# Routing a batch inside the next batch's attention, with the gate as extra columns of two projections

## The chip, the core and the metric

The kernel runs on one core of one Trainium2 chip. The metric is the device time of one execution in microseconds (us), lower is better. Each execution is one launch; the weights and the input lie in HBM at its start, the output at its end.

## The reference, cut to what matters

Eight images of 3x96x96 and eight texts of 512x192 become eight sequences of 768 rows of 192. After a long-convolution block comes a transformer block with a mixture of experts:

```python
h = layernorm(h); x = h                         # the block's own input
qkv = ln(x, ln1_g, ln1_b) @ qkv_w               # 12 heads of 16
x = x + softmax(q @ k.T / 4) @ v @ proj_w + proj_b
h2 = ln(x, ln2_g, ln2_b)
logits = h2 @ gate_w + gate_b                   # 8 experts
wts, sel = top_k(logits, 2); wts = softmax(wts)
for e in range(8):                              # HIDDEN 768
    res += cw[:, e] * (gelu(h2 @ w1[e] + b1[e]) @ w2[e] + b2[e])
out = h_resid + x + res
```

All is fp32. There are 6144 rows, 48 tiles of 128 rows (`NT`), six tiles (`TB`) per batch, and 12288 pairs of row and expert.

## The kernel before

The program is a row of phases, each a block in which the five engines run their own instruction streams and wait for each other's semaphores. Between blocks all engines meet; GpSimd drains its queue first. The phases are embedding, projections, convolution, output mix, attention, routing, experts.

The residual `h_resid` (the tile `H`), the transformer's input and running value `X` (`x_proj_then_x`), a third big buffer `GY` (`gate_then_w2`) and a fourth, `XS` (`short_then_w1`), stay in SBUF from phase to phase and change their content. In attention `GY` holds values, weights of the softmax and the bf16 parts; `XS` holds queries and keys. In the experts `GY` holds the second expert weights W2 and `XS` the first, W1.

**Output mix** (`mix_out_phase`) makes `H` tile by tile on TensorE, adds it on VectorE (line 666), and normalises it into `X`; GpSimd makes the reciprocal roots with a power operation (`rsqrt_on_pool`, line 161).

**Attention** (`attention_phase`) runs batch by batch. A batch has 36 micro-steps (`M_ALL`); in each, TensorE does four exp scores (line 1043, bf16 split in parts), four plain scores 17 micro-steps ahead (line 1034) and the weighted values of the step before (line 1054). VectorE takes the row maxima of the plain scores from three PSUM banks in turn (line 1301); ScalarE takes the exponentials (line 1216). The order is written out by hand: next to these, in bank 7, run the preparation jobs of the next batch (`prep_job`: transposes, values, queries and keys, micro-steps 1 to 13) and a table `B6` of jobs for this one: maxima turned and split (`m0` to `m2`), output turned and divided (`o..`), and `tail0` to `tail6`, which project the output of the batch before and add it to `X` (line 1348). `STAT_AT` places the row statistics of the new `X`. GpSimd makes the low bf16 parts (line 954) and places the values (line 965); SP moves queries and keys through HBM. After the last batch a short loop projects its output, and the statistics become `core.rstd` for all tiles.

**Routing** (`route_phase`) starts when attention has ended. GpSimd adds `X` to `H` (line 1510), SP writes `H` to the HBM tensor `total`, loads W1 and W2 and the biases. VectorE normalises each tile (line 1592), TensorE transposes it, ScalarE applies the affine, TensorE makes the gate sums. For each quarter of the tiles VectorE then runs a chain of small operations, each waiting for the one before (lines 1640 to 1679: two maxima with their places, the softmax weights, the place of each row in its expert's list), with a matmul for the counts. Then it copies each normalised row twice (line 1597), and GpSimd scatters 128 rows at a time into the HBM tensor `slot_x` (line 1522, 96 times). At the end VectorE makes the tables of tiles and experts, and GpSimd fills up the last tile of each expert with 8 more scatters (line 1527).

**Experts** (`expert_phase`) takes 104 tiles of slots, two at a time; GpSimd adds each result to `total` with an accumulating scatter (line 1822), one waiting for the other. At the end `total` is copied to the output.

Of the kernel before, what the change touches and what calls it, by code (L numbers as in the profile page):

```python
# [13 lines left out]
F32 = mybir.dt.float32  # L14
BF16 = mybir.dt.bfloat16
# [6 lines left out]
P = 128  # L22
# [57 lines left out]
def shape_tables():  # L80
# [16 lines left out]
    for d in range(N_IMG):  # L97
# [14 lines left out]
        "before": np.triu(np.ones((P, P), f32), 1),  # L112
    }
# [7 lines left out]
class Core:  # L121


    def __init__(self, nc, a, out, ctx):
# [5 lines left out]
        self.H = sb("h_resid", [P, NT * D])  # L130
        self.XA = sb("x_proj_then_x", [P, NT * D])
        self.GY = sb("gate_then_w2", [P, NT * D])
# [15 lines left out]
        self.b2 = sb("expert_b2", [P, E, D])  # L148
# [3 lines left out]
        self.W2 = self.GY[:, :].rearrange("p (e j n) -> p e j n", e=E, j=KH)  # L152
# [426 lines left out]
def mix_out_phase(core):  # L579
# [3 lines left out]
    with ExitStack() as ctx:  # L583
# [5 lines left out]

        w_out = sb("w_out", [HALF + 1, 2, D])  # L590
        yt = sb("y_tile", [P, 2, D])
# [9 lines left out]
        with nc.Block() as block:  # L601
            @block.sync
            def _(sp):
                sp.dma_start(w_out[0:HALF, :, :], a["w_out"].rearrange("(c k) n -> k c n", c=2)).then_inc(w_ready, 16)
                sp.dma_start(w_out[HALF:HALF + 1, 1, :], a["b_out"].rearrange("(a c) -> a c", a=1)).then_inc(w_ready, 16)

            @block.gpsimd
            def _(pool):
                nc.gpsimd.memset(sT[HALF:HALF + 1, :, :, :], 1.0).then_inc(ones, 1)
                pool.wait_ge(ones, 1)  # L610
                with pool.Fori(0, B - 1) as b:
                    pool.wait_ge(var_set, b + 1)
                    nc.gpsimd.tensor_tensor(rstd[:, :], var[:, :], core.powers[:, 0:TB], ALU.pow).then_inc(rstd_set, 1)
# [7 lines left out]
            def _(act):  # L621
                for u in range(2):
                    nc.scalar.activation(yt[:, u, :], core.GY[:, col(u, D)], ACT.Copy).then_inc(yt_set, 1)
                with act.Fori(1, NP) as i:
                    for u in range(2):
                        act.wait_ge(t_ready, i * 2 + (u - 1))
                        nc.scalar.activation(yt[:, u, :], core.GY[:, col(i * 2 + u, D)], ACT.Copy).then_inc(yt_set, 1)

            @block.tensor
            def _(pe):  # L630
# [21 lines left out]
                pair(NP - 1, True)  # L652

# [89 lines left out]
def attention_phase(core):  # L743
# [13 lines left out]
    with ExitStack() as ctx:  # L757
# [3 lines left out]
        def sem(name):  # L761
# [7 lines left out]
        VN = core.GY[:, at:at + TB * D].rearrange("p (i c) -> p i c", i=TB)  # L769
        at += TB * D  # L770
# [5 lines left out]
        ov = core.GY[:, at:at + 2 * QH].rearrange("p (u t) -> p u t", u=2)  # L776

        qkv_w = sb("qkv_w", [HALF, 2, 3 * D])
        proj_w = sb("proj_w", [HALF + 1, 2, D])
        aff = sb("affine1", [HALF, 2, 4])  # L780
        xn = sb("xn", [P, 2, D])
        hT = sb("hT", [HALF, 2, S])
# [3 lines left out]
        mx = sb("half_max", [P, NG, GH * TB, 2])  # L786
        mxq = sb("score_max", [P, NG, GH * TB])
        nm = sb("minus_max", [GH * TB, 2, P])
        nm_parts = sb("minus_max_parts", [GH * TB, NG, 3, P], BF16)
        rc = sb("recip_denom", [P, HB, GH])  # L790
        one_exp = sb("one_exp", [1, 1])
        O = sb("attn_out", [P, TB, D])
        oT = sb("attn_outT", [HALF + 1, 2, 2, P])
        qk_dram = nc.dram_tensor("qk_parts", (3, 2 * D, S), BF16, kind="Internal").ap()

        w_in, const_set, xn_set = sem("w_in"), sem("const_set"), sem("xn_set")
        prep_ready, prep_free, h_part, r_set, m_part, l_set = (sem(n) for n in ("prep_ready", "prep_free", "h_part", "r_set", "m_part", "l_set"))
        v_set, v_full, aff_in = sem("v_set"), sem("v_full"), sem("aff_in")
        qk_out = [sem(f"qk_out{t}") for t in range(3)]
        turned0, by_act0, by_dve0, made0 = sem("turned0"), sem("by_act0"), sem("by_dve0"), sem("made0")  # L800
        out_turned, out_copied, out_made, out_added = sem("out_turned"), sem("out_copied"), sem("out_made"), sem("out_added")
# [4 lines left out]
        dve_step, var_set, pool_step, rstd_set = sem("dve_step"), sem("var_set"), sem("pool_step"), sem("rstd_set")  # L806
# [14 lines left out]
              16: "o00", 17: "o01", 19: "m2", 20: "o10", 26: "o11", 31: "m0", 33: "o20"}  # L821
        assert len(B6) == 16 and TB == 6
        ORDER = list(B6.values())
        LATE = ["o21"] + [f"tail{j}" for j in range(TB + 1)]
        FIRST = [what for what in ORDER if what not in LATE]
        STAT_AT = 18
# [44 lines left out]
        with nc.Block() as block:  # L871
            @block.sync
            def _(sp):
                sp.dma_start(aff[:, :, :], a["affine"].rearrange("(c k) t -> k c t", c=2)).then_inc(aff_in, 16)
                for c in range(2):
                    for w in range(2):
                        own = qkv_w[:, c, 0:2 * D].rearrange("k (g w n) -> k g w n", g=NG, w=2)[:, :, w, :]
                        sp.dma_start(own, a["qkv_w"][c * HALF:(c + 1) * HALF, w * D:(w + 1) * D].rearrange("k (g n) -> k g n", g=NG)).then_inc(w_in, 16)
                sp.dma_start(qkv_w[:, :, 2 * D:3 * D], a["qkv_w"][:, 2 * D:3 * D].rearrange("(c k) n -> k c n", c=2)).then_inc(w_in, 16)
                sp.dma_start(proj_w[0:HALF, :, :], a["proj_w"].rearrange("(c k) n -> k c n", c=2)).then_inc(w_in, 16)  # L880
                sp.dma_start(proj_w[HALF:HALF + 1, 1, :], a["proj_b"].rearrange("(a c) -> a c", a=1)).then_inc(w_in, 16)

# [28 lines left out]

                parts_out(0, 0)
# [7 lines left out]
                maxima_in(0, 0)  # L920
                for b in range(B - 1):
# [9 lines left out]
                    maxima_in(b, 2)  # L931
                    group_done(b, 1)
# [6 lines left out]
                maxima_in(B - 1, 1)  # L939
                maxima_in(B - 1, 2)  # L940

            @block.gpsimd
            def _(pool):
                pool.wait_ge(xn_set, TB)
                nc.gpsimd.memset(V[:, :, :, HD:HD + 1], 1.0).then_inc(const_set, 1)
                nc.gpsimd.memset(V[:, :, :, HD + 1:32], 0.0).then_inc(const_set, 1)
                pool.wait_ge(const_set, 2)
# [8 lines left out]
                def place_values(nb, before):  # L956


                    pool.wait_ge(v_set, nb * TB + TB)
                    for g in range(NG):  # L960
                        hs = slice(g * GH, (g + 1) * GH)
                        ones = V[:, :, hs, HD:HD + 1].broadcast_to((P, TB, GH, HD))
                        if before is not None:
# [455 lines left out]


def route_phase(core):

# [561 lines left out]
```

## Time and profile before

| | |
|---|---|
| median of 3 runs | 2007.58 us (2007.1 to 2008.5) |
| the profiled execution | 2006.85 us |
| its span, first to last instruction | 2004.6 us |
| mean granted clock of TensorE | 0.903 |
| busy in the span: PE, DVE, ACT, POOL | 1705.2, 1255.3, 893.3, 418.8 us |

PE is TensorE, DVE VectorE, ACT ScalarE, POOL GpSimd, SP the engine that issues most DMAs. Times in the rows are microseconds from the span's start unless marked ns; L1301 is line 1301 of the kernel. An arrow `<-` in square brackets names what ended the idle time before the instruction. The granted clock is a share of TensorE's full 2.4 GHz: 0.50 is its lower level, 1.2 GHz.

### The profile page before, as it was taken

Reading aid. Unit: us, or ns where it says so; the run is one execution under the profiler, and the core shown is the slowest. Engines: PE = TensorE matmul, PEld = TensorE weight load, DVE = VectorE, ACT = ScalarE, POOL = GpSimd, SP = SyncE. Lnnn points to the kernel's source line nnn. Section 1 sums busy time; section 2 is a strip of 40 time slices with the busy share of each in tenths; the row PEclk is TensorE's granted clock in tenths of the full one; section 3 lists DMA queues with packets and bytes.
Section 4 is the critical chain, followed back from the end, with each engine's and each line's share of the span. In section 5 each row is a group of like instructions: output and inputs, shape, how many; then the busy total and the mean of one; then the engine's idle time right before and its main releaser. Section 6 shows DMA issues by size and latency. Waiting matters only on the chain. (4 is left out here: it accounts for less than half of the span.)

```text
span 2004.6 us, 38506 instructions
## 1 busy us (share of the span) xinstructions
PE 1705.2 (85%) x12188; PEld 1153.7 (58%) x12189; DVE 1255.3 (63%) x3301; ACT 893.3 (45%) x2332; POOL 418.8 (21%) x323
## 2 busy tenths in 40 slices
PE   4998897669999999999999999754308999999993
PEld 3776786533444444444443434344307999999993
DVE  4577336958888888787979798165633444444440
ACT  0344112124776767676767677532203333333331
POOL 2000211230101010101010000256551433333332
PEclk7999998867999999999999999955558999999996
DMA  3000871050413223232322221054412333333334
GB/s 106 13 0 0 249 240 34 0 107 12 84 25 77 32 61 49 60 49 60 49 60 46 39 54 21 20 164 148 131 64 48 54 52 51 54 55 50 53 48 110
DMA packets 137599, 131.89 MB, mean 66 GB/s; under 512 B 33478, under 2 KB 133778, under 8 KB 137371
## 3 DMA queue, kind: packets, MB, share of 16 engines
q1 hardware_dynamic: 112202, 102.81, 22.1%
q0 software_dynamic: 19968, 20.57, 6.3%
q10 hardware_dynamic: 5328, 7.24, 1.2%
q8 instruction: 55, 0.90, 0.2%
q14 instruction: 46, 0.37, 0.1%
HBM read 89.60 MB, written 45.24 MB: 67 GB/s over the span
## 5 line engine op out<-in xcount | busy, mean ns | idle before, releaser
L1301 DVE TENSOR_REDUCE half_max<-ps 128x1 f32<-128x384 f32 x1152 | 574.7, 548 | 88.1 <-PE ps L1034 79.7
L1216 ACT ACTIVATE short_then_w<-ps 128x384 f32<-128x384 f32 x768 | 333.4, 494 | 156.4 <-PE ps L1043 155.1
L1034 PE MATMUL ps<-short_then_w 96*128 96x384 bf16 x1152 | 387.0, 338 | 13.0 <-DMA short_then_w<-qk_parts 7.3
L1043 PE MATMUL ps<-short_then_w 99*128 99x384 bf16 x1152 | 375.4, 330 | 3.3 <-ACT short_then_w L1216 2.3
L1894 ACT ACTIVATE hiddenT<-ps,x_proj_then_x 128x128 f32<-128x128 f32 x624 | 167.0, 400 | 293.9 <-PE ps L1857 293.9
L1043 PEld LDWEIGHTS ps<-short_then_w 99*128 99x128 bf16 x1152 | 111.2, 97 | 250.1 <-ACT short_then_w L1216 91.3
L1822 POOL DMA_INDIRECT total<-slot_out,slot_out_at x104 | 169.9, 1634 | 323.0 <-DMA total<-slot_out,slot_out_at 268.7
L1871 PE MATMUL ps<-gate_then_w,hiddenT 128*128 x1248 | 216.5, 330 | 0.0
L1871 PEld LDWEIGHTS ps<-gate_then_w,hiddenT 128*128 128x128 f32 x1248 | 201.4, 190 | 6.2
L1216 ACT ACTIVATE gate_then_w<-ps 128x384 f32<-128x384 f32 x384 | 166.9, 493 | 49.5 <-PE ps L1043 48.3
L1034 PEld LDWEIGHTS ps<-short_then_w 96*128 96x128 bf16 x1152 | 113.2, 98 | 107.8 <-DVE half_max L1301 41.3
L1054 PE MATMUL ps<-short_then_w,gate_then_w 128*32 128x384 f32 x1536 | 164.3, 499 | 6.6 <-ACT gate_then_w L1207 6.2
L1927 DVE TENSOR_TENSOR slot_sum<-ps,expert_b 128x192 f32<-128x192 f32 x104 | 37.2, 358 | 193.0 <-PE ps L1871 193.0
L1851 PE MATMUL ps<-x_hT,x_proj_then_x 128*128 128x128 f32 x1248 | 149.6, 277 | 0.6 <-ACT hiddenT L1894 0.6
L1851 PEld LDWEIGHTS ps<-x_hT,x_proj_then_x 128*128 128x128 f32 x1248 | 145.2, 194 | 0.9 <-issue 0.8
L1913 DVE COPY x_proj_then_x<-short_then_w 128x1158 f32 x104 | 79.5, 766 | 89.5 <-issue 44.9
L954 POOL TENSOR_TENSOR gate_then_w<-qk_rest,gate_then_w 128x768 bf16<-128x768 f32 x21 | 34.6, 1646 | 390.1 <-ACT gate_then_w L1203 390.1
L1522 POOL DMA_INDIRECT slot_x<-send,send_at x96 | 93.8, 977 | 66.6 <-DVE send_at L1601 45.6
L965 POOL TENSOR_TENSOR gate_then_w<-gate_then_w 128x384 f32<-128x384 f32 x24 | 20.7, 867 | 337.3 <-PE ps L1054 317.5
L409 PE MATMUL ps<-w_in,hnT 96*128 96x192 f32 (+1 forms) x288 | 88.6, 389 | 0.0
L410 PE MATMUL ps<-w_in,hnT 97*128 97x192 f32 (+1 forms) x288 | 86.8, 382 | 0.0
L1540 PE MATMUL ps<-ident,r_xn 128*96 128x128 f32 x96 | 31.3, 430 | 63.9 <-DVE r_xn L1592 63.7
(219 smaller groups left out, 2406.7 us busy)
## 6 DMA issues: line engine op xcount, KB each, us to landing
short_then_w<-qk_parts SPq DMA_DIRECT2D x282, 96.0 KB, 3.8
toeplitz<-filt_rows SPq DMA_DIRECT2D x48, 512.0 KB, 5.4
qk_parts<-gate_then_w SPq DMA_DIRECT2D x24, 576.0 KB, 3.0
slot_rows<-slot_x SPq DMA_DIRECT2D x104, 96.0 KB, 1.9
total<-h_resid SPq DMA_DIRECT2D x8, 576.0 KB, 7.5
gate_then_w<-in_w SPq DMA_DIRECT2D x8, 576.0 KB
slot_rows<-slot_x SPq DMA_DIRECT2D x104, 33.0 KB, 1.9
h_resid<-in_txt ACTq DMA_DIRECT2D x8, 384.0 KB, 9.5
```

Of the source, the lines that this page charges most:

```text
L409: nc.tensor.matmul(ps[:, bank + u, at:at + cols], hnT[0:HALF, w, 0, t], w_in[0:HALF, 0, c0:c0 + cols], start=True, stop=False)
L410: mm = nc.tensor.matmul(ps[:, bank + u, at:at + cols], hnT[:, w, 1, t], w_in[:, 1, c0:c0 + cols], start=False, stop=True)
L1034: nc.tensor.matmul(ps[:, k % SB, 0:QH], QS[0:SPLIT, g * GH + h, i * P:(i + 1) * P], KS[0:SPLIT, g * GH + h, half * QH:(half + 1) * QH], st ...
L1043: nc.tensor.matmul(ps[:, SB + c % XB, 0:QH], KS[:, g * GH + h, j * P:(j + 1) * P], QS[:, g * GH + h, half * QH:(half + 1) * QH], start=Tru ...
L1054: mm = nc.tensor.matmul(ps[32 * h:32 * h + 32, VB, 0:QH], V[:, j, g * GH + h, :], PT[M % 3][:, h, :], start=(j == 0), stop=(j == TB - 1))
L1216: nc.scalar.activation(PT[M % 3][:, h, :], ps[:, SB + c % XB, 0:QH], ACT.Exp, scale=HD ** -0.5).then_inc(exp_set, 1)
L1301: nc.vector.tensor_reduce(mx[:, g, k // 2, k % 2:k % 2 + 1], ps[:, k % SB, 0:QH], AX.X, ALU.max).then_inc(mx_set, 1)
L1522: pool.indirect_dma_start(core.slot_x, bass.IndirectOffsetOnAxis(ap=send_at[:, u, k:k + 1], axis=0), send[:, u, k, :], None).then_inc(sent ...
L1822: pool.indirect_dma_start(core.total, bass.IndirectOffsetOnAxis(ap=ys_at[:, u, 0:1], axis=0), ys[:, u, :], None, compute_op=ALU.add).then_ ...
L1851: nc.tensor.matmul(ps[:, 1 + 2 * t + m // 3, m % 3 * P:(m % 3 + 1) * P], w1s[:, v, t, m * P:(m + 1) * P], hT[:, v, t, 0, :], start=(m % 3 ...
L1871: mm = nc.tensor.matmul(ps[:, 5 + t, 0:D], heT[:, v, t, k, :], w, start=(k == 0), stop=(k == KH - 1))
L1894: op = nc.scalar.activation(heT[:, v, t, k, :], ps[:, 1 + 2 * t + k // 3, k % 3 * P:(k % 3 + 1) * P], ACT.Gelu, bias=w1s[:, v, t, HID + QH ...
```

## The change

Routing is no longer a phase. Its parts go to four places.

1. In the **output mix**: the residual of each batch is written to `total` as soon as it is made. The weights of the attention's projections are loaded here. The first layer norm's affine is folded into `qkv_w` (scale into the rows, shift as one more row), so that the affine of each transposed tile in attention becomes a plain copy. The second norm's scale and the centring are folded into the gate's weights, and these are multiplied by the projection: `qkv_w` and `proj_w` get 8 (`E`) more columns. The value projection then gives each row's gate sum of `X`, the output projection that of the attention's result.
2. In **attention of batch b**: the routing of batch b-1. VectorE adds the two gate sums in each tail job. Six operations combine the row statistics and 25 form the chain; `PARTS_AT` sets them one by one behind the maxima of micro-steps 23 to 33. A new job `count` (eight bf16 matmuls, micro-step 29) makes the places within the batch, ScalarE's exponential stands in micro-step 30. GpSimd makes the rows to send in three passes over the whole batch between placing the values of group 0 and those of groups 1 and 2, later issues 12 scatters, and adds `X` to `total` with one accumulating DMA. SP loads one expert's W2 per batch into `H`, which is free.
3. **After the last batch**: the routing of that batch, the tables of tiles, and the fill scatters, in attention's block. SP loads W1 while the last groups end, the last W2, and both biases.
4. `expert_b2` lies in `GY`, W2 in `H`. The expert phase is as before.

The diff's core (left out: semaphore names, tiles, the operations that are only moved, and the whole of `route_phase`, which is removed; its `tile_tables` moves to attention's end):

```diff
 # mix_out_phase
+                sp.dma_start(aff[:, :, :], a["affine"].rearrange("(c k) t -> k c t", c=2)).then_inc(w_in, 16)
...
+                for b in range(B):
+                    sp.wait_ge(h_set, b * TB + (TB + 2))
+                    sp.dma_start(core.total[b * S:(b + 1) * S, :]..., core.H[...]).then_inc(total_in, 16)
+                sp.wait_ge(total_in, 16 * B)
 # ... on ScalarE, after the last tile
+                for c in range(2):
+                    nc.scalar.activation(core.qkv_w[0:HALF, c, 0:3 * D], core.qkv_w[0:HALF, c, 0:3 * D], ACT.Copy, scale=aff[:, c, 0:1])
...
 # attention_phase: the placing of the work
+              16: "o00", 17: "o01", 19: "m2", 20: "o10", 26: "o11", 29: "count", 31: "m0", 33: "o20"}
+        STAT_AT = 17
+        MOMENTS, CHAIN = 6, 25
+        PARTS_AT = {23: (0, 1, 2, 3), 24: (4, 5), 25: (6, 7, 8, 9), 26: (10, 11, 12, 13), 27: (14, 15, 16, 17), 28: (18, 19, 20),
+                    30: (21, 22, 23, 24), 31: (25, 26, 27, 28), 33: (29, 30)}
+        EXP_AT = 30
 # VectorE
                     for q in range(half * 2, half * 2 + 2):
                         maximum(b, t, q)
+                        if q < len(parts):
+                            route_part(routed, parts[q])
+                def chain_part(b, k, bank):
+                    if k == 0:
+                        dve.wait_ge(rstd2_set, b + 1)
+                        op = nc.vector.tensor_tensor(logit[:, :, :], logit[:, :, :], per_expert(rstd2[:, :]), ALU.mult)
+                    else:
+                        dve.wait_ge(chain, done)
+                    if k == 1:
+                        op = nc.vector.tensor_tensor(logit[:, :, :], logit[:, :, :], per_tile(core.gate_bias[:, :]), ALU.add)
+                    elif k in (2, 8):
+                        op = nc.vector.tensor_reduce(top[:, k // 8, :], logit[:, :, :], AX.X, ALU.max)
+                    elif k in (3, 9):
+                        op = nc.vector.tensor_tensor(at_max[:, :, :], logit[:, :, :], per_expert(top[:, k // 8, :]), ALU.is_ge)
...
 # GpSimd
+                def deviation(b):
+                    pool.wait_ge(var2_set, b + 1)
+                    nc.gpsimd.tensor_scalar(rstd2[:, :], var2[:, :], EPS, None, ALU.add).then_inc(pool_step, 1)
+                    pool.wait_ge(pool_step, b + 1)
+                    nc.gpsimd.tensor_tensor(rstd2[:, :], rstd2[:, :], core.powers[:, 0:TB], ALU.pow).then_inc(rstd2_set, 1)
+                def rows_to_send(b):
...
+                    nc.gpsimd.tensor_tensor(rows[0], X[...], mean, ALU.subtract).then_inc(rows_set, 1)
+                    nc.gpsimd.tensor_copy(send[:, :, :, D], ids[...]).then_inc(rows_set, 1)
+                    nc.gpsimd.tensor_tensor(rows[1], rows[0], scale, ALU.mult).then_inc(rows_set, 1)
+                    nc.gpsimd.tensor_tensor(rows[0], rows[0], scale, ALU.mult).then_inc(rows_set, 1)
+                for b in range(B):
+                    if b < B - 1:
+                        low_parts(b + 1)
+                        keep_gate(b + 1)
+                        place_group(b + 1, 0, b)
+                    if b > 0:
+                        deviation(b - 1)
+                        rows_to_send(b - 1)
+                    if b < B - 1:
+                        place_group(b + 1, 1, b)
+                        place_group(b + 1, 2, b)
+                    if b > 0:
+                        send_rows(b - 1)
+                        add_to_total(b - 1)
+                deviation(B - 1)
+                rows_to_send(B - 1)
+                add_to_total(B - 1)
+                send_rows(B - 1)
+                pool.wait_ge(fill_set, 1)
...
-PHASES = (embed_phase, project_phase, conv_phase, mix_out_phase, attention_phase, route_phase, expert_phase)
+PHASES = (embed_phase, project_phase, conv_phase, mix_out_phase, attention_phase, expert_phase)
```

## Rows read from the trace of the kernel before

**Rows 1.** Stages: start:end, length, busy (count) per engine, clock, DMA share, GB/s

```profile
785.00:890.00 105.00, 102.19 (x693) 46.93 (x691) 86.75 (x204) 73.60 (x177) 7.50 (x6) 1.00 0.26 52
...
1299.00:1341.00 42.00, 18.06 (x80) 15.45 (x80) 28.76 (x54) 10.47 (x27) 22.63 (x12) 0.50 0.52 156
1341.00:1493.00 152.00, 50.60 (x226) 43.61 (x224) 80.82 (x351) 28.85 (x74) 101.51 (x104) 0.50 0.43 130
```

**Rows 2.** Waits of 1299 to 1504: us in total, times, longest

```profile
POOL slot_x L1522 <- DVE send_at L1601: 45.6, 27, 19.5
```

**Rows 3.** Timeline, end of the routing: start, us, engine, line, operation

```profile
1491.42 0.96 POOL L1527 DMA_INDIRECT slot_x<-empty_rows,fill_at  x1 [0.31 <-issue]
1503.20 0.35 SPq L1790 DMA_DIRECT2D x_affine<-in_affine  x1
```

**Rows 4.** Instructions of line 1471 (a block's end): ns min/median/max, first and last start

```profile
L1471 POOLq DRAIN  x1: 8551/8551/8551, 1494.4 to 1494.4; - x1
```

**Rows 5.** VectorE's timeline in a middle batch of attention

```profile
848.28 0.20 DVE L1308 CAST minus_max_parts<-minus_max 24x128 bf16<-24x128 f32 x1
848.41 0.54 DVE L1301 TENSOR_REDUCE half_max<-ps 128x1 f32<-128x384 f32 x1
848.88 0.27 DVE L1312 TENSOR_TENSOR minus_max<-minus_max,minus_max_parts 24x128 f32<-24x128 f32 x1
...
870.37 1.95 DVE L1301 TENSOR_REDUCE half_max<-ps 128x1 f32<-128x384 f32 x4 [0.26 <-PE ps L1034]
```

**Rows 6.** TensorE's timeline in the same batch

```profile
862.10 0.85 PE L1054 MATMUL ps<-short_then_w,gate_then_w 128*32 128x384 f32 x8
```

**Rows 7.** GpSimd's timeline in the same batch

```profile
823.92 1.65 POOL L954 TENSOR_TENSOR gate_then_w<-qk_rest,gate_then_w 128x768 bf16<-128x768 f32 x1 [42.12 <-ACT gate_then_w L1203]
...
886.32 0.87 POOL L965 TENSOR_TENSOR gate_then_w<-gate_then_w 128x384 f32<-128x384 f32 x1 [27.14 <-PE ps L1054]
```

**Rows 8.** VectorE's timeline at the batch's end

```profile
886.34 0.96 DVE L1265 TENSOR_SCALAR xn<-x_proj_then_x,ln_mean,rstd 128x192 f32<-128x192 f32 x1
```

**Rows 9.** Instructions of line 1592

```profile
L1592 DVE TENSOR_SCALAR r_xn<-x_proj_then_x,ln_mean,rstd x48: 361/374/2667, 1304.0 to 1436.9; 128x192 f32 x32, 128x192 f32<-128x192 f32 x16
```

**Rows 10.** Instructions of line 1510

```profile
L1510 POOL TENSOR_TENSOR h_resid<-h_resid,x_proj_then_x x8: 2617/2626/2635, 1299.4 to 1317.5; 128x1152 f32<-128x1152 f32 x8
```

**Rows 11.** Instructions of line 1301

```profile
L1301 DVE TENSOR_REDUCE half_max<-ps x1152: 527/548/559, 438.2 to 1249.7; 128x1 f32<-128x384 f32 x192
```

**Rows 12.** Timeline, end of the output mix and start of attention

```profile
392.48 6.16 POOL L161 TENSOR_TENSOR rstd<-rstd,minus_half 128x36 f32<-128x36 f32 x1
393.50 0.37 DVE L692 TENSOR_SCALAR x_proj_then_x<-h_resid,h_mean,h_rstd 128x192 f32<-128x192 f32 x1
...
406.40 2.30 POOL L161 TENSOR_TENSOR rstd<-rstd,minus_half 128x12 f32<-128x12 f32 x1
...
415.72 10.81 PE L993 MATMUL ps<-hT,qkv_w 96*128 96x384 f32 x24 [2.99 <-DMA proj_w<-in_proj_b]
```

**Rows 13.** Timeline, end of attention

```profile
1284.14 0.85 PE L1054 MATMUL ps<-gate_then_w 128*32 128x384 f32 x8 [0.58 <-ACT gate_then_w L1216]
...
1296.24 0.17 DVE L178 SCALAR_TENSOR_TENSOR ln_var<-ln_var,ln_dif 128x6 f32<-128x6 f32 x1
...
1296.82 1.36 POOL L161 TENSOR_TENSOR rstd<-rstd,minus_half 128x6 f32<-128x6 f32 x1
```

**Rows 14.** Timeline, VectorE's chain for a quarter of the tiles

```profile
1329.63 0.25 DVE L1643 TENSOR_REDUCE top<-logit 128x12 f32<-128x96 f32 x1
1329.92 0.26 DVE L1644 TENSOR_TENSOR at_max<-logit,top 128x96 f32<-128x96 f32 x1
```

**Rows 15.** Groups of instructions: count, busy us, mean ns, idle before

```profile
L1822 POOL DMA_INDIRECT total<-slot_out,slot_out_at x104 | 169.9, 1634 | 323.0 <-DMA total<-slot_out,slot_out_at 268.7 <-DVEq L1934 50.6 <-issue 3.8
...
L1017 PE MATMUL ps<-qkv_w,hT 96*128 96x192 f32 x168 | 34.9, 329 | 0.7
...
L1188 ACT ACTIVATE hT<-ps,affine 96x128 f32<-96x128 f32 x84 | 33.3, 447 | 0.3 <-PE ps L1014 0.3
```

More of the change, by code:

```diff
@@ new lines, in attention_phase @@
+        mean2, dif2, var2, rstd2 = (sb("r_" + k, [P, TB]) for k in ("mean", "dif", "var", "rstd"))
+        base, place, chosen = sb("slot_base", [P, E]), sb("place", [P, TB, E]), sb("chosen", [P, TB, E])
+        slot_f = sb("slot_f", [P, TB, TOPK])
+        steps = sb("steps", [P, NSLOT])
+        ids = sb("ids", [P, NT, TOPK])
+        spare, unread = sb("spare", [P, E]), sb("unread", [P, E])
+        empty = sb("empty_row", [P, SLOTW])
+        send = sb("send", [P, TB, TOPK, SLOTW])
+        send_at = sb("send_at", [P, TB, TOPK], U32)
@@ new lines, in attention_phase @@
+        fill_at = sb("fill_at", [P, E], U32)
+        count, tiles, gap, miss, fill_f = (sb(k, [P, E]) for k in ("count", "tiles", "gap", "missing", "fill_f"))
+        ends = sb("ends", [P, 4, E])
+        past_n = sb("past_n", [P, NSLOT])
+        spent = R[:, :, :].rearrange("p a t -> p (a t)")
+        past = spent[:, 0:NSLOT * E].rearrange("p (s e) -> p s e", e=E)
+        full = spent[:, NSLOT * E:NSLOT * E + E * NT].rearrange("p (e n) -> p e n", e=E)
+        before_f = send[:, 0, 0, 0:P]
@@ L1218, in batch @@
                                 read_prep(b + 1, M - PREP_AT)
+                            if h == 1 and not first and M == EXP_AT:
+                                exp_of_difference(b - 1)
                         if M == 0 and not first:
@@ L1319, in maxima, with route_part @@
+                def route_part(b, k):
+                    if k < MOMENTS:
+                        moment_part(b, k)
+                    else:
+                        chain_part(b, k - MOMENTS, 0 if b == B - 1 else JB)
+                def maxima(b, t, half, parts_of=None, routed=None, parts=()):
                     for q in range(half * 2, half * 2 + 2):
@@ L1681, in tile_tables @@
+                made = 0
+                def then(op):
+                    nonlocal made
+                    made += 1
+                    op.then_inc(table_step, 1)
+                    dve.wait_ge(table_step, made)
                 def tile_tables():
+                    then(nc.vector.scalar_tensor_tensor(count[:, :], steps[:, 0:E], -float(NT * P), base[:, :], ALU.mult, ALU.add))
                     each = count[:, :].rearrange("p (e a) -> p e a", a=1).broadcast_to((P, E, NT))
```

640 lines of the change are left out of this document (331 added, 309 removed).

## The prediction, made before the changed kernel ran

> **What bounds the kernel now.** I read the stage table first. It shows that a middle batch of attention is TensorE's: 102 of 105 us busy at the full clock of 2.4 GHz, VectorE 87 beside it. Then comes a stretch of some 200 us, from the end of attention to the experts, in which no engine is near full and the clock is at its lower level, 1.2 GHz: the routing stage [rows 1]. The waits of that stretch say that GpSimd's scatters wait for VectorE's addresses, 45.6 us of it, so the stage is one thread: normalise, gate, route, scatter, a quarter of the batch at a time [rows 2]. The timeline of its end shows the last fill scatter starting at 1491.42 and the experts' first instruction at 1503.20 [rows 3]; between them lies mostly a drain of GpSimd at the block's end, 8.55 us [rows 4]. So the stage ends 1503.2 us into the span, and attention's last row statistics are combined at 1296.24 [rows 13]. The expert stage isn't touched by the change; I leave its 500 us as they are.
>
> Inside attention the DVE timeline matters: in a plain micro-step the four maxima take 1.95 us and VectorE waits 0.26 for TensorE, so a micro-step is 2.21 and VectorE has 0.26 to spare [rows 5]. That slack is small, and the change spends it.
>
> **What goes.** The stage from 1298.7 to 1503.2 goes as a stage. What must still follow the last batch is counted below and set against 1503.2.
>
> **The tail after the last batch.** The row statistics end as before; six gate rows of VectorE in the output loop add some 0.5 us (estimate, six short ones at 0.08). The power op of GpSimd ends 1.94 us after L178 starts, 1296.24 to 1298.18 [rows 13], so with the 0.5 at 1298.7. Then two threads run. GpSimd makes the rows to send: three passes over 128x1152, which the nearest row prices at 2.63 each [rows 10], and a small copy and hand-overs, 0.5: to 1307.1. VectorE does the 25 chain operations, one waiting for the other. For 96 elements such a step is 0.29 (1329.63 to 1329.92) [rows 14]; for 48 I take 0.25, between 0.17 (six elements, [rows 13]) and 0.29. Fourteen of them, then the counting matmuls (eight; eight in a row took 0.85 at full clock [rows 6], so 1.7 at half clock), then ten more; one runs beside the counts.
>
> Whether the two threads hinder each other is the question of this case. Where VectorE's tensor_scalar from SBUF met a GpSimd tensor_tensor, it took 0.96 instead of 0.37 (393.50, the same shape alone), to just past the end of GpSimd's 0.87 (886.34 against 886.32) [rows 7, 8, 12]; in the routing stage the same form took up to 2.67 at a median of 0.37, beside the passes of 2.63 [rows 9, 10]. Operations that read PSUM were not touched: the maximum was 559 ns at most over 1152 [rows 11]. No row shows the form that the chain mostly has, two SBUF inputs, beside such a pass. Its bounds are nothing (as the PSUM readers) and the rest of each pass (as the SBUF readers); it is nearest to the SBUF readers, so I take the block. The power op of GpSimd doesn't block: 0.37 beside its 6.16 us [rows 12].
>
> The Trainium skill (SBUF — State Buffer, section "Who interferes with whom") says of just this form that a VectorE instruction with two SBUF inputs contends with a GpSimd instruction that reads SBUF, and that the later one waits for the whole of the earlier. By that rule the sum comes out at the 1899 below, by the PSUM readers' row at the 1862 of the first rival. Of the two-input form no run here shows it yet; taken for every GpSimd read it doesn't agree with the power op's row.
>
> Blocked, chain steps k0, k1 and k3 each wait for a pass and k3 leaves at 1307.2; ten more are done at 1309.7, the counts at 1311.4, the last ten at 1313.9. GpSimd's added-row DMA for the last batch lies between 1307.1 and 1313.9. Its issue is not in the trace: at least 0.96 (one scatter of 128 rows, [rows 3]), at most 9.8 (six times the 1.63 of an accumulating scatter, [rows 15]); 3 as the value taken, hidden here up to 6.8. Then 12 sends at 1.27 (0.96 and 0.31 of issue, [rows 3]), 15.2, and seven steps of the eight fills, 8.9: the last fill starts at 1338.0. From the last fill to the experts it was 11.78, which stays. Experts start at 1349.8 instead of 1503.2: **-153.4**. Unblocked, the chain ends at 1306.4, GpSimd is free at 1310.1, the last fill starts at 1334.2, experts at 1346.0: -157.2.
> The weights that SP loads here (W1 of the last experts, the last W2, both biases, some 3.5 MB) start at 1285 and at the 130 GB/s of the old stage [rows 1] need 27 us, to 1312; GpSimd's thread covers 26 us more. Without that cover each us later costs one.
>
> **Attention's start.** TensorE waited 2.99 us for the projection weights' DMA, and started at 415.72 [rows 12]. They are now loaded in the output-mix stage; the transposed rows were ready by then, and their affine pass shrinks to a copy: **-2.9** (0 if the ones row of GpSimd is late, which needs over 3 us of a memset).
> In the mix stage the folds come after TensorE's last matmul: four wide and ten narrow fp32 matmuls and seven copies of ScalarE, some 9 us at half clock (estimate, from 0.33 per 192-column pass at full clock [rows 15]), to about 406. VectorE and GpSimd need until 408.7 there, when the last power op ends (406.40 and 2.30) [rows 12]; the residual's DMA to the total is issued in time for that too. **0**; without the cover up to 5.
>
> **A batch of attention.** Per batch 1 to 6, micro-steps 23 to 35 get 31 VectorE operations. One such inserted operation costs 0.13 of VectorE (848.28 to 848.41; the maximum after it 0.47) [rows 5]; at 0.14 they are 4.3. The 13 micro-steps have 13 x 0.26 = 3.4 to spare, of which 0.9 goes to the jobs that are there already: 2.5. The wait for GpSimd's power op, 1.94 against three maxima, adds 0.4. Excess 2.2. TensorE's count, 0.85, falls into the time that VectorE needs to catch up. Eight more columns on 48 passes are 48 x 8 x 329/192 ns = 0.66; ScalarE's affine, two of 0.447 per tile [rows 15], becomes one copy, which saves at most 2.7 of an engine that isn't the bound: I take 0.5. Unblocked: 2.2 + 0.66 - 0.5 = 2.4 a batch.
> Blocked, GpSimd's three passes begin just when the chain does, since the same power op releases both: 8.4 us, in which VectorE can do only three maxima and a reduction, 1.5; it stands 6.9. Behind the standing chain operation are the maxima, and TensorE waits for those to reuse its three score banks: it may run three ahead, 1.4. So 2.2 + 6.9 - 1.4 + 0.2 = 7.9 a batch, **+47.4** for six. Batch 0 has no chain, batch 7 no maxima: together **+1.4** (columns and count).
> GpSimd itself has room: between placing the last values and the next low parts it waited 42.1 us [rows 7], and 12 sends and the added-row DMA need 18.
>
> **Sum.** The profiled execution took 2006.85, its span 2004.6 and 2.25 around it; the median of the runs, 2007.58, is 0.7 more (0.04%). 2006.85 - 153.4 - 2.9 + 47.4 + 1.4 = **1899**.
>
> **Rivals.**
> No block: two-input operations run beside GpSimd's passes. For it: nothing in the trace shows one blocked, and the power op blocks nobody. Against it: every SBUF reader that met a pass was. 2006.85 - 157.2 - 2.9 + 6 x 2.4 + 1.4 = 1862.
> A longer tail: the added-row DMA at 9.8 twice and a drain that grows with the rows sent, 19456 for 13312 (+4). The first of the two follows batch 6's sends: its count is some 11 us before the last weighted values (1284.1, [rows 13]), its chain ends at 1277, the sends at 1292, and 4 us are free until the last power op can start. The second has 6.8. So 6 + 3 + 4 = 13, and 1912 with the block; or SP's loads outlast their cover. For it: 768 rows are described by GpSimd in one go; against it, the drain was no longer for what it did.
> Slower than before: the sends, not overlapping as they do in the routing stage, take so long inside attention that the low parts start late. Free are 42.1 us; to lose the 108 of gain in six batches each must be 18 late, so 12 sends of 4.8 us each. For it: accumulating scatters follow each other at over 4 us in the experts. Against it: there each waits for the one before, here none does, and a plain one took 1.27. Just above that price: 2007 or more.
>
> **Chances.** Block 0.58 (1882 to 1915), no block 0.30 (1848 to 1877), longer tail 0.08 (1912 to 1930), slower 0.02, others 0.02. Range 1850 to 1915: both large cases, with the ends of the small prices. The likeliest alone: 1882 to 1915. A difference of 0.2% (4 us) is about what a measurement here can tell from none. Faster 0.97, same 0.01, slower 0.02.
>
> **What would show it.** Batches of attention 113 us apart instead of 105.4, with VectorE's chain operations of 2 to 2.6 us beside GpSimd's passes near micro-step 25 and TensorE waiting for the maxima there: block. Batches of 107 to 108 with chain operations of 0.2: no block. TensorE's first projection at about 413; the experts' first instruction some 65 us after attention's last weighted values (1284.1 in the old trace), the last of it a drain near 8.5. What would make it wrong: a batch over 116, a drain over 12, or a wait of TensorE for keys and queries, which were never late before.

## The result, and the profile after

The changed kernel takes 1882.4 us in the median (1878.8 to 1883.3, 4 runs) against 2007.9: a ratio of 0.937 (95% interval 0.936 to 0.939), 125.5 us gained where 108 were forecast. The profiled execution took 1883.32, its span 1881.5.

The hold-up of VectorE that the forecast took as the likeliest is there. Timeline of the changed kernel, batch 3, micro-steps 25 and 26, GpSimd and VectorE (start, us, engine, line, operation):

```profile
873.29 1.36 POOL L1127 TENSOR_TENSOR r_rstd<-r_rstd,minus_half 128x6 f32<-128x6 f32 x1
874.64 2.10 POOL L1136 TENSOR_TENSOR send<-x_proj_then_x,r_mean 128x1152 f32<-128x1152 f32 x1
874.69 2.12 DVE L1605 TENSOR_TENSOR logit<-logit,r_rstd 128x48 f32<-128x48 f32 x1 [0.39 <-POOL r_rstd L1127]
...
876.98 2.11 POOL L1141 TENSOR_TENSOR send<-send,r_rstd 128x1152 f32<-128x1152 f32 x1
877.21 1.94 DVE L1609 TENSOR_TENSOR logit<-logit,gate_bias 128x48 f32<-128x48 f32 x1
...
879.16 2.11 POOL L1143 TENSOR_TENSOR send<-send,r_rstd 128x1152 f32<-128x1152 f32 x1
879.54 0.18 DVE L1611 TENSOR_REDUCE top<-logit 128x6 f32<-128x48 f32 x1
...
880.11 1.22 DVE L1613 TENSOR_TENSOR at_max<-logit,top 128x48 f32<-128x48 f32 x1
881.23 0.87 POOL L1114 TENSOR_TENSOR gate_then_values<-gate_then_values 128x384 f32<-128x384 f32 x1
...
881.73 0.44 DVE L1615 SCALAR_TENSOR_TENSOR at_max<-steps,at_max 128x48 f32<-128x48 f32 x1
...
883.13 0.19 DVE L1619 SCALAR_TENSOR_TENSOR pick<-steps,first 128x48 f32<-128x48 f32 x1
```

Read each VectorE line against the GpSimd line above it. An operation on 48 elements takes 0.19 alone (L1619), but 2.12, 1.94, 1.22 and 0.44 when a GpSimd operation is under way, and each time it ends within 0.1 us of that operation's end (874.64 + 2.10 = 876.74, and 874.69 + 2.12 = 876.81). L1611 stands beside the third pass and takes 0.18: it has one input, the others have two. The excess is 5.72 - 4 x 0.19 = 5.0 us. The wait for the power operation is 0.39.

What this does to TensorE: micro-step 25, micro-step 26, and 27 with 28 as stretches (length, busy us and count of TensorE, its weight loads, VectorE, ScalarE, GpSimd, then clock, DMA share, GB/s), and below them a stretch behind the same place in batch 1; then two of the waits of 874 to 884 (us in total, times, longest), and last micro-step 26 of batch 3 in the kernel before:

```profile
872.95:875.50 2.55, 2.27 (x17) 0.88 (x16) 2.16 (x4) 2.02 (x6) 2.47 (x3) 1.00 1.03 168
875.50:883.27 7.77, 4.43 (x20) 1.65 (x19) 7.77 (x14) 2.44 (x6) 6.44 (x5) 0.78 0.44 62
883.27:887.83 4.56, 4.56 (x33) 1.75 (x32) 4.53 (x18) 2.80 (x7) 0.00 (x0) 0.99 0.02 4
...
656.00:660.00 4.00, 4.00 (x18) 1.40 (x17) 3.17 (x12) 1.18 (x3) 0.00 (x0) 0.50 0.00 0
```

```profile
PE ps L1259 <- DVE gate_then_values L1545: 3.3, 2, 1.8
...
DVE logit L1605 <- POOL r_rstd L1127: 0.4, 1, 0.4
```

```profile
861.35:863.89 2.54, 2.54 (x21) 1.22 (x20) 2.28 (x5) 1.97 (x6) 0.00 (x0) 1.00 1.13 143
```

Micro-step 26 took 2.54 before and takes 7.77; TensorE is busy for 4.43 of it and stands for 3.3, waiting for the maxima (L1545) behind the held operations. It also loses its clock there: 0.78 in the mean of the stretch, where it was 1.00, and its work of that micro-step takes 1.9 longer (4.43 for 2.54). In batch 1 the clock stayed at the lower level, 1.2 GHz, for the 4 us behind the hold-up, and that batch took 113.96; batches 2 to 6 took 112.4 (105.4 before).

The maxima that read PSUM are untouched beside the same passes (compare [rows 11]):

```profile
L1545 DVE TENSOR_REDUCE gate_then_values<-ps x1152: 503/547/560, 435.6 to 1291.2; 128x1 f32<-128x384 f32 x192
```

The first of them starts at 435.6 instead of 438.2 [rows 11]: the start of attention gave 2.6 (1.6 to 4.6 in the other runs below, which share that code).

The tail, timeline from the last weighted values to the experts (answers to [rows 3, 13]), and the block's end (answers to [rows 4]):

```profile
1325.47 0.85 PE L1279 MATMUL ps<-gate_then_values 128*32 128x384 f32 x8 [0.58 <-ACT gate_then_values L1460]
...
1330.82 1.62 POOL L1156 DMA_DIRECT2D total<-x_proj_then_x  x1
...
1336.05 0.17 DVE L1584 SCALAR_TENSOR_TENSOR r_var<-r_var,r_dif 128x6 f32<-128x6 f32 x1
...
1336.66 1.36 POOL L1127 TENSOR_TENSOR r_rstd<-r_rstd,minus_half 128x6 f32<-128x6 f32 x1
...
1350.00 1.09 POOL L1151 DMA_INDIRECT slot_x<-send,send_at  x1 [3.87 <-DVEq L1657]
...
1374.41 0.97 POOL L1196 DMA_INDIRECT slot_x<-empty_row,fill_at  x1 [0.30 <-issue]
1381.15 0.34 SPq L1888 DMA_DIRECT2D x_affine<-in_affine  x1
```

```profile
L990 POOLq DRAIN  x1: 3905/3905/3905, 1377.0 to 1377.0; - x1
```

From the last weighted values to the experts 55.7 us pass, where it was 219.1 [rows 3, 13].

The whole, term by term, of the profiled executions: attention's start -2.64; its eight batches from there to the last weighted values +43.98 (889.91 for 845.93); from there to the experts -163.38; the experts themselves -1.05 (500.35 for 501.40, the same code); what lies around the span -0.43. Together -123.5, and 2006.85 - 123.5 = 1883.3.

### The profile page after: what moved, and what is told of

Read it like the earlier page. It is cut to its first block and busy times, and to the rows that moved or that the text cites. A ratio compares the mean times of both kernels' runs of the same rounds, so it can differ in the third digit from the quotient of the medians.

```text
span 1881.5 us, 37290 instructions
## 1 busy us (share of the span) xinstructions
PE 1665.7 (89%) x11976; PEld 1107.2 (59%) x11977; DVE 1229.1 (65%) x3205; ACT 842.8 (45%) x2207; POOL 466.7 (25%) x381
## 5 line engine op out<-in xcount | busy, mean ns | idle before, releaser
L1545 DVE TENSOR_REDUCE gate_then_values<-ps 128x1 f32<-128x384 f32 x1152 | 581.9, 548 | 78.4 <-PE ps L1259 69.8
L1259 PE MATMUL ps<-short_then_w 96*128 96x384 bf16 x1152 | 391.7, 342 | 33.9 <-DVE gate_then_values L1545 25.9
L1969 PE MATMUL ps<-h_resid_then_w,hiddenT 128*128 x1248 | 216.5, 330 | 0.0
L1460 ACT ACTIVATE gate_then_values<-ps 128x384 f32<-128x384 f32 x384 | 168.3, 493 | 82.8 <-PE ps L1268 81.3
L1969 PEld LDWEIGHTS ps<-h_resid_then_w,hiddenT 128*128 128x128 f32 x1248 | 201.4, 190 | 6.2
L1279 PE MATMUL ps<-short_then_w,gate_then_values 128*32 128x384 f32 x1536 | 166.3, 505 | 5.9 <-ACT h_resid_then_w L1451 5.5
L2025 DVE TENSOR_TENSOR slot_sum<-ps,gate_then_values 128x192 f32<-128x192 f32 x104 | 37.2, 358 | 193.2 <-PE ps L1969 193.2
L1105 POOL TENSOR_TENSOR gate_then_values<-qk_rest,gate_then_values 128x768 bf16<-128x768 f32 x21 | 34.5, 1645 | 283.8 <-ACT gate_then_values L1443 283.8
L1955 PE MATMUL ps<-x_hT,x_proj_then_x 64*128 64x128 f32 x1248 | 83.7, 280 | 0.0
L1279 PE MATMUL ps<-gate_then_values 128*32 128x384 f32 x768 | 82.5, 502 | 0.6 <-ACT gate_then_values L1460 0.6
```

The source lines that it names most:

```text
L1259: nc.tensor.matmul(ps[:, k % SB, 0:QH], QS[0:SPLIT, g * GH + h, i * P:(i + 1) * P], KS[0:SPLIT, g * GH + h, half * QH:(half + 1) * QH], st ...
L1279: mm = nc.tensor.matmul(ps[32 * h:32 * h + 32, VB, 0:QH], V[:, j, g * GH + h, :], PT[M % 3][:, h, :], start=(j == 0), stop=(j == TB - 1))
L1460: nc.scalar.activation(PT[M % 3][:, h, :], ps[:, SB + c % XB, 0:QH], ACT.Exp, scale=HD ** -0.5).then_inc(exp_set, 1)
L1545: nc.vector.tensor_reduce(mx[:, g, k // 2, k % 2:k % 2 + 1], ps[:, k % SB, 0:QH], AX.X, ALU.max).then_inc(mx_set, 1)
L1955: mm = nc.tensor.matmul(ps[:, 1 + 2 * t + r, m * P:(m + 1) * P], w1s[rows, v, t, HID + m * P:HID + (m + 1) * P], hT[rows, v, t, 1, :], sta ...
L1969: mm = nc.tensor.matmul(ps[:, 5 + t, 0:D], heT[:, v, t, k, :], w, start=(k == 0), stop=(k == KH - 1))
```

## The experiments

**1. The chain later.** The same instructions; only VectorE's moments, its chain with ScalarE's exponential, the count and the last of the row statistics stand in other micro-steps, the chain behind the passes.

```diff
-B6 = {..., 26: "o11", 29: "count", 31: "m0", 33: "o20"}
+B6 = {..., 26: "o11", 31: "m0", 32: "count", 33: "o20"}
-PARTS_AT = {23: (0, 1, 2, 3), 24: (4, 5), 25: (6, 7, 8, 9), ..., 33: (29, 30)}
-EXP_AT = 30
+PARTS_AT = {22: (0, 1, 2, 3), 23: (4, 5), 28: (6, 7, 8, 9), ..., 35: (29, 30)}
+EXP_AT = 33
-if not first and STAT_AT <= M < STAT_AT + TB:
+if not first and STAT_AT <= M < STAT_AT + TB - 1:
     stat(b, M - STAT_AT)
+if not first and M == STAT_AT + TB - 2:
+    stat(b, TB - 1)
```

> The change, with only the moments, the chain and the count moved: moments at micro-steps 22 and 23, chain from 28 to 35, count at 32, so that GpSimd's three passes (about 6.6 us from micro-step 24 on) are over before VectorE's first chain operation. The same instructions run as before. Theory (the passes hold up VectorE's operations with two SBUF inputs): chain operations take 0.2 us, micro-step 26 falls from 7.8 back to about 2.6, a batch takes about 107.3 instead of 112.4 and batch 1 the same; the whole about 1851. Rival (the price is the added VectorE work and the wait for GpSimd's power operation, which only moves with the chain): a batch stays at 112, the whole at 1883.

Measured: 1854.5 us (ratio 0.924, 0.922 to 0.925). Its timeline, batch 3 (first GpSimd alone, at two batches; then both engines):

```profile
751.57 1.37 POOL L1127 TENSOR_TENSOR r_rstd<-r_rstd,minus_half 128x6 f32<-128x6 f32 x1
859.00 1.36 POOL L1127 TENSOR_TENSOR r_rstd<-r_rstd,minus_half 128x6 f32<-128x6 f32 x1
...
864.87 2.11 POOL L1143 TENSOR_TENSOR send<-send,r_rstd 128x1152 f32<-128x1152 f32 x1
865.49 1.02 DVE L1545 TENSOR_REDUCE gate_then_values<-ps 128x1 f32<-128x384 f32 x2 [0.26 <-PE ps L1259]
...
869.43 0.20 DVE L1605 TENSOR_TENSOR logit<-logit,r_rstd 128x48 f32<-128x48 f32 x1
```

A batch is 107.4 (859.00 - 751.57), batch 1 too (107.25); L1605 takes 0.20. The passes take 2.1 as before. So the place of the passes beside the chain was the price, 5 us a batch and 31 in all, and everything else that was added, VectorE's operations and TensorE's columns and count together, only 2.0 (107.4 for 105.4). The whole should then be 1851; it is 3 more because of what the rows below show at the end of attention (VectorE's last variance, then GpSimd):

```profile
1303.88 0.17 DVE L1584 SCALAR_TENSOR_TENSOR r_var<-r_var,r_dif 128x6 f32<-128x6 f32 x1
```

```profile
1305.41 0.96 POOL L1151 DMA_INDIRECT slot_x<-send,send_at  x1 [0.30 <-issue]
1306.38 1.61 POOL L1156 DMA_DIRECT2D total<-x_proj_then_x  x1
1307.36 0.95 POOL L1125 TENSOR_SCALAR r_rstd<-r_var 128x6 f32<-128x6 f32 x1
```

Batch 6's sends now go out later, and the last batch's power operation stands behind them on GpSimd. From the last scores to the experts it is 60.6 us, where the change as it was made had 56.6.

**2. The last rows by ScalarE.** One row is X times the reciprocal deviation plus a shift; GpSimd makes the shift (two operations of six elements), ScalarE the rows.

```diff
-rows_to_send(B - 1)
+last_row_shift(B - 1)      # -mean * rstd, and the rows' numbers
 ...
+for i in range(TB):
+    nc.scalar.activation(send[:, i, :, 0:D], X[:, ...], ACT.Identity,
+                         scale=rstd2[:, i:i + 1], bias=row_shift[:, i:i + 1])
```

> The change, with the rows of the last batch made by six ScalarE activations instead of GpSimd's three passes; batches 0 to 6 as they are. Theory: without a pass beside it the last chain takes 6.5 us instead of 11.6, the first of the last sends goes out about 5 us earlier after the power operation and the whole falls by 5, to 1878. Rival (the tail waits for something else, the weights' loads or the added-row transfer): the experts start as before, 1883.

Measured: 1877.6 (ratio 0.936, 0.934 to 0.937), 4.9 less than the change. The two ratios' intervals overlap; the traces show the gain: from the end of the power operation to the first send 6.5 us instead of 12.0, and from the last scores to the experts 51.4 instead of 56.6. The loads and the added-row transfer weren't the limit.

**3. Passes that only write.** The three passes become memsets of the same rows; the kernel leaves out the rows' content, so that its output isn't the reference's.

```diff
-nc.gpsimd.tensor_tensor(rows[0], X[...], mean, ALU.subtract).then_inc(rows_set, 1)
+nc.gpsimd.memset(rows[0], 1.0).then_inc(rows_set, 1)
 ...                                   # the same for the two multiplications
```

> The change with the three GpSimd passes made memsets of the same rows (the rows sent are constants). The power operation, its wait and all of VectorE's work stay. If a pass holds VectorE up because it reads SBUF, the chain operations take 0.2 us beside the memsets and a batch about 107.3; if any GpSimd instruction on SBUF does it, each of the first chain operations still waits for the rest of a memset; if the wait for the power operation is the price, a batch stays at 112.

Measured: 1850.3 in one run, a batch 108.0. Timeline, batch 1:

```profile
645.12 1.35 POOL L1127 TENSOR_TENSOR r_rstd<-r_rstd,minus_half 128x6 f32<-128x6 f32 x1
646.43 1.06 POOL L1136 MEMSET send<- 128x1152 f32 x1
646.57 0.21 DVE L1604 TENSOR_TENSOR logit<-logit,r_rstd 128x48 f32<-128x48 f32 x1 [0.42 <-issue]
...
647.16 0.20 DVE L1608 TENSOR_TENSOR logit<-logit,gate_bias 128x48 f32<-128x48 f32 x1
```

The chain stands where the change put it, waits 0.42 for the power operation, and takes 0.21 and 0.20 beside memsets of 1.06. Neither the wait for the power operation nor GpSimd being busy is the price: it is gone when the passes no longer read. The batch is 0.7 above the forecast of 107.3; one chain operation still meets GpSimd's placing of the values, which reads, and takes 0.78 there instead of 0.20.

**4. The drain.** Two runs with fewer added-row transfers, to learn why the drain at the block's end had shrunk. What isn't transferred is missing from the total.

```diff
 def add_to_total(b):
+    if b < B - 1:
+        return
```

> The change without the added-row transfers of batches 0 to 6 (their attention output is left out of the total), so that GpSimd issues 105 transfers in the block instead of 112, about the 104 of the routing stage of the kernel before. If the drain at the block's end (8.55 us before, 3.90 after) goes by how many rows GpSimd has described in the block, it comes back to 8 us or so; if it goes by what was issued in the last tens of microseconds, it stays at 3.9. Attention itself: no change over 0.5 us in a batch, since the issue is hidden.

The second leaves out the last one too:

```diff
-add_to_total(B - 1)
```

> The change without any added-row transfer (the attention output is left out of the total): GpSimd issues 96 sends and 8 fills in the block, as the routing stage of the kernel before did. If the transfers that aren't indirect shorten the drain (8.55 us with none, 5.17 with one, 3.90 with eight), it is 8.55 here; if the drain has to do with what else runs in the block, it is not.

They took 1886.0 and 1886.2, one run each. The block's end in the one with one transfer, and in the one with none:

```profile
L990 POOLq DRAIN  x1: 5171/5171/5171, 1379.1 to 1379.1; - x1
```

```profile
L990 POOLq DRAIN  x1: 8561/8561/8561, 1375.2 to 1375.2; - x1
```

With one transfer the drain is 5.17, which neither reading of that run's expectation had. With none it is 8.56, the 8.55 of the kernel before [rows 4], as the second run's expectation had it. So the drain falls with the number of GpSimd's transfers in the block that aren't indirect (8.56, 5.17, 3.90 for 0, 1 and 8), beside the same 104 indirect ones. It was 3.905 in every run with eight, whenever the sends went out. Why is open; the experts' block, with 104 accumulating scatters and none of the other kind, has 6.09 in all these kernels. That attention would not move was wrong: in the first run four batches took 113.0 to 113.9, and the clock came back later behind the hold-up there, as in batch 1 above (0.52 and 0.62 in the two stretches of 4 us behind one of them). One batch did so in the second run (114.0); whether the edit has to do with it isn't shown.

**5. Both edits**, the chain later and the last rows by ScalarE.

> The change with both edits: the chain later in the micro-steps (as in the run that moved it) and the last rows by ScalarE (as in the run that did that alone). Theory: the two remove the same hold-up at two places that don't overlap, so their gains add, 28 and 5 us of 1882.4: about 1850, batches of 107.4, the last chain 6.5 us. Rival (the tail then waits for the weights that SyncE loads there, or for the rows): 1854, as the chain moved alone.

Measured: 1855.8 (ratio 0.924, 0.923 to 0.925): no better than the chain alone, 6 above the theory's 1850. The gains don't add. The last chain is short (6.5 us), but the last power operation ends 10.2 us after the last variance, 2.0 in the change: GpSimd's sends of batch 6, and in this version a wait for their landing, stand ahead of it. The time is near the rival's 1854, but neither of the two things that the rival named was it.

**6. Batch 7's chain early**, on top of both edits.

```diff
+PARTS_LAST = {22: (0, 1, 2, 3), 23: (4, 5), 25: tuple(range(6, 21)), 33: tuple(range(21, 31))}
-parts = () if first else PARTS_AT.get(M, ())
+parts = () if first else (PARTS_LAST if last else PARTS_AT).get(M, ())
```

> The run with both edits came to 1855.8, not 1850: with the chain later, GpSimd's sends of batch 6 end 3.4 us after VectorE's last variance, and the last power operation stands behind them. Here batch 7 alone, where VectorE has no maxima after micro-step 18, has the chain early again (one after the other from micro-step 25, the rest at 33). Theory: the power operation starts at once, from the last scores to the experts it is 51.5 us again as in the run with ScalarE's rows alone instead of 59.4, and the whole is 1848. Rival (something other than those sends delays the last batch): 1856.

Measured: 1853.7 (ratio 0.922, 0.921 to 0.924), 2 of the 8 us that the theory had. GpSimd, the end of batch 6's sends:

```profile
1303.81 0.96 POOL L1163 DMA_INDIRECT slot_x<-send,send_at  x1 [0.30 <-issue]
1304.77 1.61 POOL L1168 DMA_DIRECT2D total<-x_proj_then_x  x1
1310.11 0.28 POOL L1203 TENSOR_SCALAR neg_mean<-r_mean 128x6 f32<-128x6 f32 x1 [3.73 <-DMA slot_x<-send,send_at]
```

The sends went out 1.6 us earlier than with the chain moved alone, since the count still stood at 32; and GpSimd then waited 3.73 for them to land.

**7. Statistics earlier**, on top of that: one in each of micro-steps 16 to 21.

```diff
-STAT_AT = 17
+STAT_AT = 16
-if not first and STAT_AT <= M < STAT_AT + TB - 1:
+if not first and STAT_AT <= M < STAT_AT + TB:
 ...
-if not first and M == STAT_AT + TB - 2:
-    stat(b, TB - 1)
```

> The same, with the row statistics at micro-steps 16 to 21, one in each, instead of 17 to 21 with two in the last: VectorE has 0.46 us free in micro-step 16 and nothing in 21 and 22. Theory (VectorE's added operations are what is left of a batch's price): 0.27 us less a batch, 107.2, and about 1.6 us less in all than the run beside it. Rival (TensorE's columns and count are what is left): the same to 0.3 us.

Measured: a batch 107.20 instead of 107.43, 1851.8 in all (ratio 0.921, 0.920 to 0.923). The batch shows 0.23 of the 0.27: the operation moved to micro-step 16, where VectorE had room, is nearly free there. The two totals' intervals overlap. How the 1.8 that are left (107.2 for 105.4) divide between VectorE and TensorE isn't shown.

**8. GpSimd's queue free for the last batch**: the count of batch 7 at micro-step 29, the rest of the chain at 30, and the wait for the landing behind the power operation.

```diff
-PARTS_LAST = {..., 33: tuple(range(21, 31))}
+PARTS_LAST = {..., 30: tuple(range(21, 31))}
 ...                                   # GpSimd, ahead of the last power operation, and then behind it
-pool.wait_ge(sent, (B - 1) * TB * TOPK * 16)
+    pool.wait_ge(sent, b * TB * TOPK * 16)
 ...
+if last and M in (29, 32):
+    return found + ["count"] if M == 29 else found
```

> Moving batch 7's chain to micro-step 25 gave 1853.7 for an expected 1848: its second half still stood at 33, behind the count at 32, so that batch 6's sends went out only 1.6 us earlier, and GpSimd then waited 3.7 us more for them to land before it began the last deviation. Here, on top of the earlier statistics, batch 7 alone has its count at micro-step 29 and the rest of the chain at 30, and the wait for the landing stands behind the power operation, ahead of what writes the rows. Theory (GpSimd's queue holds the last power operation up): it starts 0.3 us after the last variance, from the last scores to the experts it is 51.5 us instead of 58.4, and the whole falls from 1851.8 to about 1845. Rival (the sends' landing, slowed by the weights that SyncE loads there, sets when the rows can be written): the power operation starts early but the first of the last sends doesn't, and the whole stays within 2 us.

Measured: 1846.5 (1844.9 to 1847.0; ratio 0.920, 0.918 to 0.921), 36 us below the change and the best of these kernels. VectorE's last variance, the first chain operation, GpSimd's power operation and first send, and the experts' first instruction:

```profile
1303.69 0.20 DVE L1608 SCALAR_TENSOR_TENSOR r_var<-r_var,r_dif 128x6 f32<-128x6 f32 x1
...
1304.38 1.36 POOL L1132 TENSOR_TENSOR r_rstd<-r_rstd,minus_half 128x6 f32<-128x6 f32 x1
...
1305.78 0.21 DVE L1629 TENSOR_TENSOR logit<-logit,r_rstd 128x48 f32<-128x48 f32 x1 [1.89 <-POOL r_rstd L1132]
...
1312.26 1.10 POOL L1166 DMA_INDIRECT slot_x<-send,send_at  x1 [4.58 <-DVEq L1681]
...
1343.44 0.34 SPq L1912 DMA_DIRECT2D x_affine<-in_affine  x1
```

From the last scores to the experts it is 51.3 us: what ScalarE's rows gave alone (51.4). Run 7 had 58.4 there. Of the difference 4.9 is GpSimd's queue (the last power operation ends 2.05 after the start of the last variance, not 6.97), and 1.9 is the output loop, which ran at a clock of 1.00 here and 0.87 there. The medians differ by 5.3, and the intervals of the two ratios still overlap.

## Why the prediction was right, and where its terms were off

The direction, the mechanism and the range held; two terms of the sum were mis-sized, and their errors have one sign, so that 1899 became 1882. That lies at the lower end of the band of the case that came (1882 to 1915). The range held easily because it spans the rival case too.

**The hold-up in a batch** was forecast as 7.9 and is 7.0 in batches 2 to 6, 8.6 in batch 1. It is where the forecast had it: chain operations 0, 1 and 3 wait for a pass each. That 7.9 came so near owes something to luck, as two errors inside it go against each other. VectorE stands for 5.0, not for 6.9: the passes take 2.10, not the 2.63 of [rows 10]. (They read one tensor and a value for each tile, the row priced two whole tensors; that this makes the difference wasn't tested.) TensorE did run ahead, and stands for 3.3. But the sum had no price for its clock, and in micro-step 26 its work took 1.9 longer; in batch 1, where the clock came back later, the batch is another 1.6 longer. The excess without the block is 2.0 (run 1), not 2.4, and the 0.39 for the power operation is as forecast. Six batches: +43.5 for +47.4. Batches 0 and 7 took +0.5 for +1.4.

**No block**, the first rival, is excluded: it needs a batch of 107 to 108, which runs 1 and 3 reached only by taking the passes out of the chain's way, or their reading. The rule that the forecast set beside its rows (the Trainium skill, "SBUF — State Buffer", section "Who interferes with whom") also says that a GpSimd instruction which only writes doesn't hold up a VectorE operation with two SBUF inputs; run 3 agrees, with 0.20 beside memsets of 1.06. The forecast says that no run shows the two-input form beside a GpSimd instruction that reads; the kernel before does, in its output mix:

```profile
390.74 1.37 POOL L613 TENSOR_TENSOR h_rstd<-h_var,minus_half 128x6 f32<-128x6 f32 x1 [9.61 <-DVE h_var L686]
...
391.42 0.20 DVE L178 SCALAR_TENSOR_TENSOR ln_var<-ln_var,ln_dif 128x36 f32<-128x36 f32 x1
```

The GpSimd line is a power operation, which reads two tensors in SBUF; the VectorE line reads two as well, begins 0.7 us into it, and takes 0.20. So the rule holds here for the passes over 128x1152 and for the placing of the values, and not for the power operation, where this measurement decides.

**The tail** is the larger miss: -163.4 for -153.4. Its parts, forecast and measured, from the last weighted values:
- to the end of the power operation 14.6, measured 12.5. The output loop ran at a clock of 1.00, where the stretch of before had 0.86. The two rows below are of the changed kernel, from its last weighted values, and of run 7, from its last scores, which start 0.9 earlier: from the last scores to the last variance it is 11.5 us at a clock of 1.00, and 13.4 at 0.87. Which of the two a run gets isn't explained here.
- chain with its counts 15.2, measured 12.0: three passes at 2.10 for 2.63, and the eight counting matmuls in 0.4 us instead of 1.7. Here operations 0, 3 and 4 were held up, and operation 1 ran in the gap behind the first pass (0.21).
- sends and fills 24.1, measured 24.4, at 1.27 each as forecast.
- last fill to the experts 11.8, measured 6.7. This is the step that failed: "from the last fill to the experts it was 11.78, which stays". The drain in it doesn't stay, because the change brings added-row transfers into the block (section 4 of the experiments). The rival of a longer tail had the sign wrong: more rows came with a shorter drain. The issue of such a transfer is 1.54 to 1.62, between the bounds 0.96 and 9.8 and below the 3 taken; it was hidden.

```profile
1325.47:1336.05 10.58, 7.27 (x47) 5.56 (x47) 5.58 (x25) 2.67 (x7) 5.75 (x6) 1.00 0.84 233
```

```profile
1291.67:1305.09 13.42, 9.28 (x52) 7.13 (x48) 5.81 (x25) 3.19 (x9) 10.63 (x11) 0.87 0.82 237
```

**Attention's start** gave 2.6 for 2.9, but not as foreseen: the first projection is at 415.05, not 413.

```profile
408.13 2.30 POOL L165 TENSOR_TENSOR rstd<-rstd,minus_half 128x12 f32<-128x12 f32 x1
410.90 0.35 SPq L1030 DMA_DIRECT2D send<-in_before  x1
410.91 1.37 POOL L1093 MEMSET hT<- 1x1536 f32 x1 [0.48 <-POOLq L615]
...
415.05 2.12 PE L1215 MATMUL ps<-hT,qkv_w 96*128 96x384 f32 x5
```

The output mix ended 1.7 later (its last power operation starts at 408.13 for 406.40 [rows 12]); between its end and the first projection 2.4 us were saved (4.6 for 7.0). The conv stage, whose code is untouched, already ended 0.8 later, so at most 0.9 is left for the folds, forecast as hidden. From the conv stage's end to that power operation it is 104.5 before, 105.5 here, and 103.2 to 105.6 in the other runs with this code: no cost of the folds is shown.

**Slower than before** needed 4.8 us a send inside attention: they follow each other at 1.27 there too.

## What to carry to other kernels

Work that is moved under a busy loop has to be checked against each engine pair that meets there, not only against free time: GpSimd had 42 us free in a batch, and its three passes cost 5 us because they met VectorE's two-input operations; setting VectorE's chain three micro-steps later gave 31 us back in attention, 28 in the whole. A queue that runs in order carries such a shift on to the end: moving the chain later pushed the last sends in front of the last power operation, and the second edit gave nothing until that was mended. A drain or another fixed stretch at a block's end is not a constant of the old trace; it has to be taken with bounds like any other unknown.

## What the runs showed of the hardware that was not expected

- GpSimd's drain at the end of a block with 104 indirect transfers: 8.56 us with no other transfer of its own in the block, 5.17 with one, 3.90 with eight.
- A VectorE tensor_scalar with one SBUF tensor was held up by a GpSimd memset of one partition, 1.17 for 0.37 (the maximum and the median below), while two-input operations were not held up by memsets (run 3). The Trainium skill ("SBUF — State Buffer", section "Who interferes with whom") says that tensor_scalar, when its operands allow it, can run in a mode that uses the two ports which VectorE shares with GpSimd, and then contends with GpSimd; this row agrees. Beside a power operation of GpSimd the same form took its usual 0.37 ([rows 12]).

```profile
L1515 DVE TENSOR_SCALAR qk_rest<-x_proj_then_x,ln_mean,rstd x6: 363/372/1169, 411.2 to 413.5; 128x192 f32<-128x192 f32 x6
```

- Behind a hold-up of TensorE of some 3 us inside attention its clock came down: 0.78 to 0.86 over the stretches of such a micro-step that were read in four batches of the changed kernel, where it was 1.00 before, and up to 4 us more at the lower level behind it.
